# Column halves of 64 queries for the value product and the state's contribution of a linear-attention layer

**Profiler page.** The page is one execution under the profiler, slowest core; times in us unless marked ns, Lnnn a source line. Parts: engine busy times, 40 slices in busy tenths (PEclk is TensorE's granted clock), DMA queues, the critical chain, the costliest instruction groups (busy, mean ns, idle before and its releaser), DMA issues. The chain is left out here.

```text
span 2644.1 us, 59208 instructions
## 1 busy us (share of the span) xinstructions
PE 2438.0 (92%) x21124; PEld 1934.3 (73%) x21124; DVE 1810.7 (68%) x6019; ACT 1301.9 (49%) x2642; POOL 504.7 (19%) x694
## 2 busy tenths in 40 slices
PE   6999999999999999999997698888899988698998
PEld 5888888888888888888886455555456666577776
DVE  5567676767677767776766677777875537454677
ACT  4444454454444544454452466666566654354443
POOL 1000000000000000000000111111076416775451
PEclk8999999999999999999998899999999999899999
DMA  3000000000000000000010000000025672677421
GB/s 99 23 5 24 27 28 1 28 28 28 1 27 27 28 2 27 28 28 1 28 38 5 0 5 9 10 9 9 9 72 157 179 203 60 172 217 211 109 54 29
DMA packets 167532, 135.32 MB, mean 51 GB/s; under 512 B 18752, under 2 KB 156608, under 8 KB 165696
## 3 DMA queue, kind: packets, MB, share of 16 engines
q1 hardware_dynamic: 150928, 104.88, 13.8%
q0 software_dynamic: 12288, 25.19, 3.2%
q10 hardware_dynamic: 4016, 1.38, 0.2%
HBM read 91.54 MB, written 58.72 MB: 57 GB/s over the span
## 5 line engine op out<-in xcount | busy, mean ns | idle before, releaser
L380 ACT ACTIVATE region<-bank 128x512 f32<-128x512 f32 x128 | 77.3, 604 | 367.6 <-PE bank L803 367.6
L786 PE MATMUL bank<-V,PT 128*128 128x65 f32 x2048 | 257.0, 279 | 0.0
L1582 DVE TENSOR_REDUCE b_MX<-bank 128x1 f32<-128x512 f32 (+3 forms) x304 | 194.4, 655 | 76.5 <-PE bank L1725 42.7
L786 PEld LDWEIGHTS bank<-V,PT 128*128 128x128 f32 x2048 | 239.2, 192 | 8.8
L1321 ACT ACTIVATE b_PTb<-bank,b_scal 128x512 f32<-128x512 f32 x288 | 185.5, 688 | 91.6 <-PE bank L1753 50.2
L355 ACT ACTIVATE tmp<-bank 128x512 f32<-128x512 f32 x256 | 161.5, 653 | 126.4 <-PE bank L742 125.9
L317 POOL TENSOR_TENSOR hlo<-hT,hhi 128x512 fp32r<-128x512 f32 x16 | 23.8, 1487 | 912.2 <-ACTq L346 912.2
L1224 POOL DMA_INDIRECT sorted_in<-region,b_POS x192 | 185.2, 965 | 57.6 <-issue 57.0
L605 DVE TENSOR_TENSOR PT<-bank,mask 128x512 f32<-128x512 f32 x256 | 163.9, 681 | 18.7 <-PE bank L769 18.7
L1352 ACT ACTIVATE b_Pb<-bank,b_nb 128x512 f32<-128x512 f32 x128 | 86.7, 682 | 174.6 <-DVE b_nb L1644 170.2
L781 PEld LDWEIGHTS bank<-S,QT 64*128 64x128 f32 x2048 | 124.9, 187 | 50.7 <-issue 50.7
(11 more groups left out here) (254 smaller groups left out, 5965.9 us busy)
## 6 DMA issues: line engine op xcount, KB each, us to landing
region<-c_leaves SPq DMA_DIRECT2D x288, 97.0 KB
sorted_in<-c_zero SPq DMA_DIRECT2D x96, 192.0 KB, 3.5
region<-sorted_in SPq DMA_DIRECT2D x72, 256.0 KB, 3.8
sorted_out<-region SPq DMA_DIRECT2D x72, 256.0 KB, 2.9
xl<-L_attn_x SPq DMA_DIRECT2D x16, 256.0 KB, 3.2
x_mid<-region SPq DMA_DIRECT2D x16, 256.0 KB, 2.8
b_X<-x_mid SPq DMA_DIRECT2D x8, 512.0 KB, 3.8
out<-b_O SPq DMA_DIRECT2D x16, 256.0 KB, 2.6
```

What stands on the lines that cost most here:

```text
L786: ins = pe.matmul(ps[h][:, j * W:(j + 1) * W], PT[:, (2 * p + h) % 4, j, :], V[:, s % 2, 8 * half + 2 * j + h, :], start=False, stop=True, ...
L1582: freed(st, dve.tensor_reduce(mine[:, part, h:h + heads], ps, AX.X, ALU.max))
```

**Starting point.**

| quantity | value |
|---|---|
| median of 3 runs | 2645.42 us |
| the profiled execution's own time | 2645.92 us |
| its span in the trace | 2644.1 us |
| TensorE matmul busy | 2438.0 us (92%), 21124 instructions |
| TensorE weight load busy | 1934.3 us (73%) |
| VectorE busy | 1810.7 us (68%) |
| ScalarE busy | 1301.9 us (49%) |
| GpSimd busy | 504.7 us (19%) |

**Reference program.**

```python
Q = phi((x @ Wq).reshape(b, t, H, DH)).transpose(0, 2, 1, 3)   # phi(x) = elu(x) + 1
K = phi((x @ Wk).reshape(b, t, H, DH)).transpose(0, 2, 1, 3)
V = (x @ Wv).reshape(b, t, H, DV).transpose(0, 2, 1, 3)
S = jnp.cumsum(jnp.einsum('bhti,bhtj->bhtij', K, V), axis=2)
z = jnp.cumsum(K, axis=2)
num = jnp.einsum('bhti,bhtij->bhtj', Q, S)
den = jnp.maximum(jnp.einsum('bhti,bhti->bht', Q, z), 1e-6)[..., None]
out = (num / den).transpose(0, 2, 1, 3).reshape(b, t, H * DV) @ Wo
```

**Modification.** Both products of step "av" are split by queries. A matmul that had 128 queries as the columns of its weights becomes two with 64 queries each, which write partitions 0 to 63 and 64 to 127 of the same bank. The number of matmuls at both lines doubles, from 8 to 16 in a step at each; the moving operand (65 columns of V or of S) is the same for both halves. The products with the state, which already took 64 rows of the array each (one head of a pair on rows 0 to 63, the other on rows 64 to 127), now take 64 by 64.

```diff
@@ -776,14 +776,18 @@
                     for j in range(4):
-                        for h in range(2):
-                            r, m = slice(h * DH, (h + 1) * DH), 4 * half + j
-                            pe.matmul(ps[h][:, j * W:(j + 1) * W], QT[r, m, s * P:(s + 1) * P], S[r, s, m, :], start=(j == 0), stop=False, skip_group_check=True)
+                        for u in range(2):
+                            for h in range(2):
+                                r, m = slice(h * DH, (h + 1) * DH), 4 * half + j
+                                own, q = slice(u * (P // 2), (u + 1) * (P // 2)), s * P + u * (P // 2)
+                                pe.matmul(ps[h][own, j * W:(j + 1) * W], QT[r, m, q:q + P // 2], S[r, s, m, :], start=(j == 0), stop=False, skip_group_check=True)
                     ready(("v", s, half))
                     for h in range(2):
                         ready(("sc", p, h))
                         for j in range(4):
-                            ins = pe.matmul(ps[h][:, j * W:(j + 1) * W], PT[:, (2 * p + h) % 4, j, :], V[:, s % 2, 8 * half + 2 * j + h, :], start=False, stop=True, skip_group_check=True)
+                            for u in range(2):
+                                own = slice(u * (P // 2), (u + 1) * (P // 2))
+                                ins = pe.matmul(ps[h][own, j * W:(j + 1) * W], PT[:, (2 * p + h) % 4, j, own], V[:, s % 2, 8 * half + 2 * j + h, :], start=False, stop=True, skip_group_check=True)
                         fill(st + (h,), ins)
```

**Estimate beforehand.** The prediction took TensorE to bound the kernel where the change acts, and summed 2645 - 91 (value products) + 8 (state's products) + 10 (VectorE) = 2572 us, range 2545 to 2612 us.

**Effect.** The edit saved 3.9% of the run time.

The kernel takes 2541.03 us after the change (median of 4 runs, 2534.82 to 2541.36), against 2645.2 us before (median of 4 runs, 2636.98 to 2649.75). The ratio is 0.9607 with a 95% interval of 0.9582 to 0.9632: 104 us or 3.9% faster. The profiled execution took 2541.36 us, its span is 2539.6 us.

A forecast was written before the change was run, and what follows sets the result against it.

The forecast's parts named there:

- TensorE bounds the first layer, so what it saves comes off the end: From 400 to 1200 us TensorE is busy 795.82 of 800 us; its saving shows, less what VectorE holds back.
- The value products save 91 us: Value products in step "av": 1.22 us in place of 1.93, 0.71 us saved a step over 128 steps, 91 us.
- price of 38 ns an instruction: Time per matmul instruction of the state update, 0.61 us for 16, applied to 32 value products: 1.22 us a step.
- The state's products lose 8 us: State's products as 64 by 64: between 23 us lost at 38 ns and 10 us saved at 30 ns; about 8 lost.
- 30 ns as the best case: State's products if four quarters of the array overlap further: about 0.96 us a step, saving 10 us.
- VectorE gives back 10 us: From 830 to 837 us VectorE is busy 6.76 of 7 us, so a faster TensorE waits; about 10 us lost.
- The other side (slower, 2687 us): State's products keep 65 ns, 2.08 us for 32, 1.04 us more a step; ends 42 us later; slower had chance 0.07.

**Why the prediction was wrong in its size.**

The forecast was 2572 us with a range down to 2545 us, and the kernel took 2541.03 us. The direction and the place were right, and the sum was too small by 31 us: 73 us forecast, 104 us measured. The main cause of the measured outcome is that the same products cost TensorE much less in column halves: a piece of the array with 64 columns takes a matmul instruction every 58 ns in place of 112, and two or four such pieces run side by side where one or two did. That took 166.8 us of work off TensorE in the first layer, of which 57.7 us came back as idle time of TensorE, waiting for VectorE. The step of the forecast that failed is the price of the state's products in 64 by 64 pieces: it had a loss of 8 us, and TensorE's work on them fell by 49.5 us. The value products and VectorE's share were judged the right way and mis-sized.

**TensorE bounds the first layer, so what it saves comes off the end.** Right before the change: it was busy 795.82 of 800 us between 400 and 1200 us. After it, with 12% less work in the first layer (166.8 of 1396 us), it is busy 759.75 of the same 800 us, so it is no longer the only bound.

**The value products save 91 us.** The mechanism was right, the size too small. The price of 38 ns an instruction was read from the state update, the group behind the value products in a step, whose 16 instructions took 0.61 us; 32 of them should take 1.22 us and took 0.98. The 0.61 us hold two things that don't grow with the number of instructions: the second pair starts about 50 ns late, and the step to the 128 by 128 transposes behind the group takes 151 ns. The value products have the update behind them, which afterwards has their own form: that step takes 50 ns, and it took 205 ns before. In the single records the steady rate of the update was already a pair every 58 ns, 29 ns an instruction, and that is the rate of the new value products. With the value products alone in column halves, the kernel took 2561.37 us, 84 us less than before, and TensorE's work fell by 117.3 us in place of the 91.

**The state's products lose 8 us.** This step failed, in sign and in size. It took the update's 38 ns an instruction for a price that 64 by 64 pieces would hardly undercut, with 30 ns as the best case, and set it against the 65 ns of half as many instructions. They take 0.63 us for 32 instructions, 20 ns each, because four pieces of the array share one period of about 59 ns where two shared one of 112 ns. With the state's products alone in column halves the kernel took 2603.29 us, 43 us less than before, and TensorE's work fell by 49.5 us. The bounds missed it because the forecast extrapolated a mean time for an instruction and not the period of a piece. The timeline before held what was needed: two row halves ran at once at 65 ns an instruction where one whole array took 121 ns, and nothing in it spoke against the same doubling by columns on top. The page "TensorEngine Tiling (Array Packing)" of the Trainium skill, section "Key Properties", says that different tiles can load weights and multiply in parallel, which fits the starts 6 to 7 ns apart.

**VectorE gives back 10 us.** It was the right engine, and mis-sized: TensorE's idle time in the first layer grew by 57.7 us. The forecast put it at 10 us after a look at one crowded stretch of 7 us. The gain itself made the others: each step became 1.40 us shorter for TensorE (3.58 to 2.18) with the same VectorE work beside it, and the layer norm, the division and the state addition, which had been ready in time, now came up to 1.7 us too late. Two measurements bear on it. The two halves of the change alone save 84 and 43 us, 127 together against 104, although TensorE's work falls by as much in sum (117.3 + 49.5 = 166.8 us), so what takes the difference back is not TensorE's work. And with five of the ten instructions of each reciprocal square root left out in the first layer, the changed kernel took 2485.41 us, 56 us less, while the same cut saved only 16 us in the kernel before. The difference, 40 us, is what these runs show to be VectorE's; that the whole 57.7 us are rests on the view of waits, where the new waits all end with VectorE.

**The other side (slower, 2687 us).** It supposed that the state's products, which already lay in row halves, would keep their 65 ns an instruction with fewer columns, so that a row half's period doesn't fall. It fell from 112 to about 59 ns.

The errors cancelled in part: the work saved was put 84 us too low (83 forecast, 166.8 measured), the time given back 48 us too low (10 forecast, 57.7 measured). That the total missed by only 31 us is owed to this and not to the forecast's terms.

**What to carry to other kernels.**

For small matmuls of 32-bit floats, don't price a form by a mean over its group: find the period at which one piece of the array takes its instructions (112 ns at 128 columns of weights and 58 ns at 64 here, with 65 moving columns) and divide by the number of pieces that run side by side (a narrower piece needs more instructions, so the period alone wins nothing), then add the group's start and the changes of form around it. Let neighbours in the program lie in different pieces: with the value products in blocks of eight instructions for one column half, only part of the overlap was kept (43 against 30 ns an instruction). And when an engine that is 99% busy gets much lighter, take its saving against the next engine step by step and not as an average; here TensorE's waits for VectorE, which was 72% busy there before the change, took back about a third of the work saved (57.7 of 166.8 us).

**What the runs showed of the hardware that was not expected.**

- Matmul instructions of 64 by 64 pieces start 6 to 7 ns apart within a group of four, and on average less than 20 ns apart with the group's start and end counted (0.63 us for 32).
- A matmul for a free column half started ahead of instructions that stand before it in the program: with the value products in blocks of eight for one half, the first matmul instruction of the following group started while three instructions of the value products were still to come.
- A change of the form of the pieces has a price: from the last state's product to the first value product it took 202 ns where 64x128 met 128x128 and 146 ns where 64x64 met 128x64, and from value product to update 205 ns where 128x128 met 128x64 and 50 ns where both had 128x64. How much of it is the change itself and how much the last instruction's own period was not separated.
